# The first image's front by halves, with part of the second image's spectral convolution ahead of its last convolution block

## The chip, the cores and the metric

The kernel runs on the 8 NeuronCores of one Trainium2 chip, each with two of the 16 images; the cores exchange nothing. The metric is device microseconds of the slowest core; the reported time is the median of three runs. Lower is better. The profile shows the slowest core, here core 2.

## What is computed

```
x = x + L0(gn(x))      # per-channel likelihood network
x = x + L1(gn(x))      # long 2-D convolution by FFT, plus bias * x
x = x + L2(gn(x))      # selective state-space block
x = x + L3(gn(x))      # 5x5 position-dependent filter

L2:  xin, gate = W_in x ;  u = silu(causal_conv4(xin) + conv_b)
     dt, B, C = W_x u ;  delta = softplus(W_dt dt + 2 b_dt)
     h_t = exp(delta_t A) h_{t-1} + (delta_t u_t) B_t ;  y_t = C_t . h_t
     out = W_out ((y + D u) * silu(gate))
```

x is 16 x 96 x 32 x 32, so L = 1024 positions; L2 has 192 inner channels in two halves of 96 and 16 states. Group norm has groups of 3 channels.

## The kernel before

Three blocks run one after the other, each with its own program for every engine: a small setup, stage_a (L0 of both images, the filter spectrum of L1, and L1 of image 0) and stage_c (L1 of image 1, L2 and L3 of both). An engine works through its program in order; semaphores tie the engines together. TensorE, VectorE, ScalarE, GpSimd and SyncE (SP, which issues the DMAs) each have one queue.

**L1 by FFT.** An image goes through columns_transform (4 banks), spread_columns (copies from PSUM), rows_transform (8 chunks), times_spectrum (8 products, two VectorE instructions each), inverse_rows (8 pieces n, each two matmuls into a PSUM bank; n = 0 to 3 write partitions 0 to 63, n = 4 to 7 write partitions 64 to 127 of the same four banks), keep_rows (four transposes, PSUM to SBUF) and columns_back. An fp32 matmul leaves two records in the trace. In stage_a the work is dealt to steps by written lists: INVERSE_AT, KEEP_AT, BACK_AT and ADD_AT count steps k of the tail, 12 a turn. Step 12 + k of image 0's spectral convolution falls together with step k of image 1's tail (residual and statistics at k = 4, spread of the mean at 5, variance guard at 6, normalisation and transpose at 7, addition at 8).

**stage_c.** Every turn b has NSCAN = 24 steps q. In a turn, image b is scanned (24 tiles of 8 channels x 16 states), the front of image b + 1 (statistics, normalisation, causal convolution, low-rank product, step sizes of channel half 0) and the tail of image b - 1 run beside it. Turn -1 has only the front of image 0, and the second image's spectral convolution is dealt into it by CONV_ROWS, CONV_MULTIPLY, CONV_INVERSE and CONV_KEEP. The order on TensorE in turn -1: all column transforms, mean, variance, convolution of both channel halves c and both position halves h (8 records each), rows 0 and 1, low-rank products, step products, rows 2 to 7 as the products free the two spectrum banks, inverse 0 to 7. The step sizes (softplus by absolute value, exponential, logarithm and a rounding correction) run over all 1024 positions per instruction. They are split into a high part (`upper`) and a low part (`lower`, line 1851), which SP stacks into `dstk` by DMA; delta times u goes through DRAM (`write_du`, `load_du`) to be spread over the states.

**The scan's order.** In step q of turn 0, TensorE multiplies `dstk` with a selection (line 1603) into `pd[q % 2]`, ScalarE takes the exponential (line 1697), GpSimd multiplies the loaded du by B (line 1330), VectorE scans (line 1804) and multiplies by C (line 1346). At q = 0 ScalarE also computes the absolute value for channel half 1 (`absolute(b, 1)`, line 1672), which waits for both stacking pairs of half 0, and TensorE issues the step product of half 1; at q = 1 TensorE transforms image 1's kept rows back (`back`) and at q = 2 VectorE adds them. SP's order at the end of turn -1: write_du, stack(0, 0, 0), load_du 0, stack(0, 0, 1), load_du 1, 2, 3, then turn 0's loads.

The PSUM banks: `rot[0]` and `rot[1]` are the halves of pd[0], `rot[2]` and `rot[3]` those of py, `spec` those of pd[1]; `spare` has two more.

Of the kernel before, what the change touches and what calls it, by code (L numbers as in the profile page):

```python
# [24 lines left out]
F32 = mybir.dt.float32  # L25
F32R = mybir.dt.float32r
ALU = mybir.AluOpType
# [5 lines left out]
L = H * W  # L33
# [3 lines left out]
G3 = 3  # L37
# [304 lines left out]

def group_norm_signals(sem, tag):

    return {k: Signal(sem(f"{tag}_{k}")) for k in ("rows", "mean", "spread", "var", "guard", "rsqrt", "normed")}

# [21 lines left out]
def stage_a(nc, env, I):  # L368

    with ExitStack() as ctx:  # L370
# [712 lines left out]

CONV_ROWS, CONV_MULTIPLY = (13, 13, 17, 17, 17, 17, 17, 17), (14, 14, 17, 17, 17, 18, 18, 18)
CONV_INVERSE, CONV_KEEP = (18, 18, 18, 18, 20, 20, 20, 20), (20, 20, 21, 21)
ZERO_AT = 12
# [35 lines left out]
def stage_c(nc, env, I, D, out):  # L1122

    with ExitStack() as ctx:
# [48 lines left out]
        rot = [pd[0][:, 0:HALF], pd[0][:, HALF:L], py[:, 0:HALF], py[:, HALF:L]]  # L1173
        spec = [pd[1][:, 0:HALF], pd[1][:, HALF:L]]

        s_rot, s_rot_copied = sem("rotating_filled"), sem("rotating_copied")
# [5 lines left out]
        s_bc = Signal(sem("bc_spread"), 16 * 2)  # L1182
        g2 = group_norm_signals(sem, "gn2")
        g3 = group_norm_signals(sem, "gn3")
        bank_full = [sem(f"bank{i}_full") for i in range(SPARE)]
        bank_read = [sem(f"bank{i}_read") for i in range(SPARE)]
        s_ln = Signal(sem("softplus_ln"), 2)
        s_delta = Signal(sem("delta_done"), 2)
        s_hi = Signal(sem("hi_done"), 2)
        s_lo = Signal(sem("lo_done"), 2)  # L1190
        s_stk = [Signal(sem(f"stacked{j}"), 2 * 16 * 2) for j in range(2)]
# [17 lines left out]
        s_sums = [Signal(sem("sums_copied_dve")), Signal(sem("sums_copied_act"))]  # L1209
        stored = Signal(sem("c_stored"), 16)  # L1210
        ready = sem("c_ready")
        front_chain = sem("front_chain")
        tail_chain = sem("tail_chain")
        act_chain = Signal(sem("c_act_chain"), 8)
        late_chain = sem("late_chain")
        FRONT_LINKS, TAIL_LINKS, LATE_LINKS = 6, 3, 3

# [149 lines left out]

        @block.sync
        def _(sp):
            def stack(b, c, j):  # L1370

                wait(sp, s_lo, b, c + 1)
# [13 lines left out]
            def store(d):  # L1386

                for k in range(2):
                    wait(sp, s_sums[k], d, 1)
                    sp.dma_start(out[d][:, k * SB * C // 2:(k + 1) * SB * C // 2], sums[:, k * SB * C // 2:(k + 1) * SB * C // 2]).then_inc(stored.sem, 16)  # L1390

            def write_du(b, par, c):

                wait(sp, s_delta, b, c + 1)
                sp.dma_start(D["du"][par, c], sv[:]).then_inc(s_duw.sem, 16)

            def load_du(b, par, n):
# [8 lines left out]
                src = bass.AP(D["du"].tensor, ((par * 2 + c) * DC + g * GD) * L, [[0, NS], [L, GD], [1, L]])  # L1406
                sp.dma_start(tile(b, n)[:], src).then_inc(s_du[nth % RING], 16)

            def turn(b, use, front=False, scan=False, tail=False):
                par = b % 2  # L1410
                for q in range(NSCAN):
# [7 lines left out]
                    if front:  # L1419
# [5 lines left out]
                        if q == 17:  # L1425
                            wait(sp, s_bcw, b + 1, 16)
                            for i, dst in enumerate((bst, cst)):
                                src = bass.AP(D["bc"].tensor, ((1 - par) * 2 + i) * NS * L, [[L, NS], [0, GD], [1, L]])
                                sp.dma_start(dst[1 - par][:], src).then_inc(s_bc.sem, 16)
                        if q == 21:  # L1430
# [15 lines left out]
                    if tail and not scan and q == 22:  # L1446
                        store(b - 1)
            turns(sp, turn)
            sp.wait_ge(stored.sem, stored.at(2 * B, 0))
# [4 lines left out]
        def _(t):  # L1454
# [13 lines left out]
            def inverse(n):  # L1468

                if n == 0:  # L1470
                    t.wait_ge(s_pad, 2)
                t.wait_ge(s_prod, len(CHUNKS) * (n // INV + 1))
                inverse_rows(nc, env, 1, n, rot[n % INV]).then_inc(s_rot, 1)

# [20 lines left out]
            def turn(b, use, front=False, scan=False, tail=False):  # L1495
# [95 lines left out]
                for q in range(NSCAN):  # L1591
                    if scan:
                        c, g = SCAN[q]
                        j, sel = 2 * c + g // PER_STACK, env["sel"][:, g % PER_STACK, :]
                        if q % (NSCAN // 2) in (0, 2):
                            wait(t, s_stk[j % 2], b, (c + 1) * 16 * 2)

                        if q >= 2:
                            wait_rows_free(t, b, q - 2)
                        elif b:  # L1600
                            wait_rows_free(t, b - 1, NSCAN + q - 2)
# [17 lines left out]
                    for name, h, i in products:  # L1619
                        product(name, h, i)  # L1620
                    if b < 0:

                        for n in steps_at(CONV_ROWS, q):
                            rows(n)
                        for n in steps_at(CONV_INVERSE, q):
                            inverse(n)
                        for n in range(XJ) if q == 0 else ():
                            columns(n)
                    if scan and q in DU_AT:
                        skip_term(b, DU_AT.index(q), u[par][DU_AT.index(q)])  # L1630
                    if front and q in CONV_OPENS:
# [3 lines left out]
                        conv(c, h, (0, 1))  # L1635

            turns(t, turn)

        @block.scalar
        def _(a):  # L1640
            a.wait_ge(ready, 3)
            nc.scalar.activation(ln_one[:], ones[:], ACT.Ln).then_inc(ready, 1)

            def turn(b, use, front=False, scan=False, tail=False):
# [48 lines left out]
                for q in range(NSCAN):  # L1693
# [14 lines left out]
                    if front and q == 4:  # L1708
                        deviation("var2", st2)
                    for n in range(1, XJ, 2) if b < 0 and q == 6 else []:  # L1710
                        a.wait_ge(s_xj, n + 1)
                        spread_columns(nc.scalar.copy, env, 1, n, rot[n], s_xj_copied[1])
                    if scan and q == 4:
# [40 lines left out]
                    if tail and not scan and q == 23:  # L1754
                        sums_out(a, nc.scalar.copy, b - 1, 1)

            turns(a, turn)

# [27 lines left out]
        def _(v):  # L1786
# [5 lines left out]
            v.wait_ge(ready, 4)  # L1792

            def turn(b, use, front=False, scan=False, tail=False):
                par = b % 2
                f, d = b + 1, b - 1
                fc, tc, lc = Chain(v, front_chain, FRONT_LINKS, f), Chain(v, tail_chain, TAIL_LINKS, d), Chain(v, late_chain, LATE_LINKS, b)
                xf, uf, af = x2[1 - par], u[1 - par], acc[1 - par]
# [65 lines left out]
                for q in range(NSCAN):  # L1864
# [71 lines left out]
                    if front:  # L1936
# [12 lines left out]
                        if q == 22:  # L1949
                            lower(f, 0)  # L1950
                    if b < 0:
                        for n in range(0, XJ, 2) if q == 6 else ():
                            v.wait_ge(s_xj, n + 1)
                            spread_columns(nc.vector.tensor_copy, env, 1, n, rot[n], s_xj_copied[0])
                        for n in steps_at(CONV_MULTIPLY, q):
                            multiply(n)
                        for n in steps_at(CONV_KEEP, q):
                            v.wait_ge(s_rot, INV + n + 1)
                            keep_rows(nc, z, n, rot[n]).then_inc(s_rot_copied, 1)
                if front:  # L1960
# [3 lines left out]
                if scan:  # L1964
                    assert lc.n == LATE_LINKS, lc.n

            turns(v, turn)

# [12 lines left out]
def program(nc, I, out):  # L1981
# [5 lines left out]
    with ExitStack() as ctx:  # L1987
# [26 lines left out]
        for columns, products in ((Arena(env["late"]), Arena(env["early"])), (tiles, tiles)):  # L2014
            env["xf"].append(columns.take([128, 2, CH8, G3, NF]))
            env["prod"].append([products.take([FC, CG, G3, FPAD]) for w in range(2)])
        with ExitStack() as l0:
            env["x_in"] = [l0.enter_context(nc.semaphore(f"x_in{b}")) for b in range(B)]
# [130 lines left out]
```

## Time and profile before

| | |
|---|---|
| median of 3 runs | 508.03 us (506.19 to 508.55) |
| the profiled execution, its own time | 508.55 us |
| its span (core 2); all cores | 506.8 us; 498.0 to 506.8 |
| busy: TensorE, VectorE, ScalarE, GpSimd | 371.3, 391.2, 216.3, 161.1 us |
| mean granted TensorE clock, core 2 | 0.855 of full |
| chain that ended last | VectorE 32%, TensorE 17%, issue 10%, DMA 3% |

The span runs from the first to the last instruction of a core; the own time has the launch around it. Busy times overlap, so they don't add up to the span; the chain names, for each moment, the work that the end waited for. Times of instructions are microseconds from the span's start. The granted clock is 1.00 for 2.4 GHz and 0.50 for 1.2 GHz.

### The profile page before, as it was taken

The page shows a single profiled execution, that of the slowest core. Times are in us where ns is not written, and L with a number is a line of the kernel's source. Part 1 is how long each engine was busy: PE and PEld are TensorE (multiplying, and loading weights), DVE is VectorE, ACT ScalarE, POOL GpSimd, SP SyncE. Part 2 cuts the span into 40 slices and gives each one's busy share as a digit, 9 for nine tenths or more (in the row PEclk, how much of TensorE's full clock was granted, in tenths as well). Part 3 has the DMA queues.
Part 4 walks back from the last instruction along what each step waited for, and adds up shares of the span by engine and source line. Part 5 has one row for each costly group of instructions (what it writes and reads, how often), then busy time and mean ns, then how long its engine had stood idle before and what let it go on. Part 6 is the DMA issues. An engine that isn't in the chain of part 4 may idle for free.

```text
span 506.8 us, 4197 instructions; the slowest of 8 cores (498.0 to 506.8 us)
## 1 busy us (share of the span) xinstructions
PE 371.3 (73%) x1354; PEld 163.5 (32%) x1354; DVE 391.2 (77%) x454; ACT 216.3 (43%) x281; POOL 161.1 (32%) x97
## 2 busy tenths in 40 slices
PE   1409999878792899674588863669547989868976
PEld 1108533224231532221133210223135535425633
DVE  3775776869847405639999999879999999953995
ACT  3343779947200428154925883266743121301000
POOL 0470001000100000047465565073646793940000
PEclk9999999979886599955979976669667798979999
DMA  4760060400000003297079772593596951000600
GB/s 82 164 155 3 0 153 5 113 2 0 0 0 3 1 0 92 61 232 175 24 191 220 164 179 70 112 235 90 124 213 156 242 120 43 1 0 0 202 15 31
DMA packets 17342, 46.52 MB, mean 92 GB/s; under 512 B 5115, under 2 KB 6841, under 8 KB 17197
## 3 DMA queue, kind: packets, MB, share of 16 engines
q1 hardware_dynamic: 17321, 46.26, 39.0%
q8 instruction: 11, 0.18, 0.2%
q14 instruction: 10, 0.08, 0.1%
HBM read 30.45 MB, written 2.62 MB: 65 GB/s over the span
## 4 chain that ended last, share of the span: by engine, by line
DVE 32%; PE 17%; issue 10%; DMA 3%; ACT 3%; SPq 1%; POOL 1%; DVEq 0%; ACTq 0%; POOLq 0%
DVE delta_rows L1804 14%; DVE late L1290 5%; PE spare L1502 5%; DMA late<-du_scratch 3%; DVE late L1346 3%; PE ysum L1587 2%; DVE late L1804 2%; PE delta_rows L1513 1%; DVE early L1851 1%; PE ysum L175 1%; PE delta_rows L153 1%; PE ysum L1491 1%; ACT delta_rows L1697 1%; PE delta_rows L175 1%; PE delta_rows L1603 1%
## 5 line engine op out<-in xcount | busy, mean ns | idle before, releaser
L1330 POOL TENSOR_TENSOR late<-late,early 128x1024 f32<-128x1024 f32 x48 | 101.2, 2116 | 94.8 <-DMA late<-du_scratch 94.3
L1804 DVE TENSOR_TENSOR_SCAN delta_rows<-delta_rows,late 128x1024 f32<-128x1024 f32 x42 | 96.1, 2287 | 16.7 <-POOL late L1330 15.7
L1697 ACT ACTIVATE delta_rows<-delta_rows,w_nega 128x1024 f32<-128x1024 f32 x48 | 52.2, 1087 | 103.5 <-PE delta_rows L1603 103.2
L1603 PE MATMUL delta_rows<-dstk,w_sel 96*128 96x512 f32 x96 | 47.3, 581 | 50.9 <-DVE late L1346 38.9
L1346 DVE TENSOR_TENSOR late<-delta_rows,early 128x1024 f32<-128x1024 f32 x42 | 51.4, 1224 | 1.3
L1603 PEld LDWEIGHTS delta_rows<-dstk,w_sel 96*128 96x128 f32 x96 | 19.2, 237 | 84.8 <-DVE late L1346 50.7
L1491 PE MATMUL ysum<-late,w_ysel 128*32 128x512 f32 x192 | 41.5, 780 | 2.9 <-DVE late L1346 2.9
L1290 DVE TENSOR_TENSOR late<-late 128x768 f32<-128x768 f32 x35 | 40.5, 1197 | 0.0
L1587 PE MATMUL spare<-late,w_eye 128*128 128x384 f32 x100 | 36.8, 511 | 3.2 <-DVE late L1290 3.0
L1502 PE MATMUL spare<-early,w_wconv 96*96 96x512 f32 x64 | 31.4, 640 | 2.8 <-ACT early L1732 1.4
L579 DVE SCALAR_TENSOR_TENSOR early<-early,late,h 96x512 f32<-96x512 f32 x24 | 17.7, 737 | 16.3 <-ACT early L806 16.2
L1346 POOL TENSOR_TENSOR late<-late,early 128x1024 f32<-128x1024 f32 x6 | 15.3, 2551 | 45.5 <-DVE late L1804 45.5
L892 PE MATMUL h<-early,late 128*96 128x512 f32 x48 | 28.8, 686 | 0.6 <-DVE late L568 0.6
L1587 PE MATMUL ysum<-late,w_eye 128*128 128x384 f32 x76 | 26.0, 494 | 4.0 <-DVE late L1862 4.0
L899 PE MATMUL h<-early,late 96*96 96x512 f32 x48 | 26.8, 642 | 2.5 <-DVE early L579 2.5
L759 POOL TENSOR_TENSOR late<-late 96x1 f32<-96x1 f32 x4 | 2.2, 554 | 82.5 <-DVE late L631 82.5
L1290 POOL TENSOR_TENSOR late<-late 128x768 f32<-128x768 f32 x15 | 25.2, 1690 | 3.9 <-DVE late L1909 3.9
L1587 PEld LDWEIGHTS spare<-late,w_eye 128*128 128x128 f32 x100 | 19.4, 198 | 16.8 <-DVE late L1290 5.3
L161 DVE TENSOR_TENSOR late<-delta_rows,late 120x372 f32<-120x372 f32 x16 | 7.6, 539 | 20.0 <-PE delta_rows L153 19.9
L806 ACT ACTIVATE early<-h,late 96x512 f32<-96x512 f32 x24 | 16.3, 678 | 15.5 <-PE h L892 15.3
L587 DVE SCALAR_TENSOR_TENSOR late<-t,late,h 96x512 f32<-96x512 f32 x24 | 17.7, 739 | 2.7 <-ACT t L813 2.5
L813 ACT ACTIVATE t<-h,late 96x512 f32<-96x512 f32 x24 | 16.3, 679 | 7.1 <-PE h L899 6.7
(233 smaller groups left out, 621.0 us busy)
## 6 DMA issues: line engine op xcount, KB each, us to landing
late<-du_scratch SPq DMA_DIRECT2D x48, 512.0 KB, 9.3
dstk<-early SPq DMA_DIRECT2D x16, 192.0 KB, 4.0
early<-late SPq DMA_DIRECT2D x21, 128.0 KB, 2.4
late<-late SPq DMA_DIRECT2D x4, 567.0 KB
early<-bc_scratch SPq DMA_DIRECT2D x4, 512.0 KB, 6.8
late<-late SPq DMA_DIRECT2D x4, 504.0 KB, 5.4
du_scratch<-early SPq DMA_DIRECT2D x4, 384.0 KB, 3.1
late<-late SPq DMA_DIRECT2D x2, 697.5 KB, 6.9
```

What stands on the lines that cost most here:

```text
L579: nc.vector.scalar_tensor_tensor(out=u2[k % 2][:], in0=t2[k % 2][:], scalar=env["tanh_f"][:, 3 + s:4 + s], in1=h2[k % 2][0:C], op0=ALU.mul ...
L892: nc.tensor.matmul(h2[k % 2][0:C], env["w2"][:, s, :], tin[par][side][:, s, half(h)], start=True, stop=True).then_inc(s_h2.sem, 1)
L899: nc.tensor.matmul(h3[k % 2][:], env["w3"][:, s, :], u2[k % 2][:], start=True, stop=True).then_inc(s_h3.sem, 1)
L1290: return engine.tensor_tensor(tapped[(d * TAPS + n) % NP][:].rearrange("p (s h g) -> p s h g", s=SB, h=HEADS), xs[:, dj, di:di + SB, :].re ...
L1330: engine.tensor_tensor(tile(b, q)[:], tile(b, q)[:], bst[par][:], ALU.mult).then_inc(s_dbu.sem, 1)
L1346: engine.tensor_tensor(tile(img, q)[:], state(img, q)[:], cst[par][:], ALU.mult).then_inc(s_hc[k].sem, 1)
L1491: mm = nc.tensor.matmul(py[p, half(h)], env["ysel"][:, g % 4, :], tile(b, 3 * r + i)[:, half(h)], start=False, stop=(g % 4 == 3))
L1502: mm = nc.tensor.matmul(use.bank(f"conv{c}", h)[0:DC, :], env["wconv"][:, k, c * DC:c * DC + DC], seq[:, h * HALF + k:h * HALF + k + HALF] ...
L1587: mm = nc.tensor.matmul(inv_sum(d, k), env["eye128"][:], tapped[(d * TAPS + n) % NP][:, k * SB * C // 2:(k + 1) * SB * C // 2], start=Fals ...
L1603: mm = nc.tensor.matmul(pd[q % 2][:, half(h)], sel, dstk[j][:, half(h)], start=True, stop=True)
L1697: nc.scalar.activation(pd[q % 2][:], pd[q % 2][:], ACT.Exp, scale=env["nega"][:, c * NG + g:c * NG + g + 1]).then_inc(s_da.sem, 1)
L1804: nc.vector.tensor_tensor_scan(state(img, q)[:], pd[q % 2][:], tile(img, q)[:], 0.0, ALU.mult, ALU.add).then_inc(s_h.sem, 1)
```

## The change

1. In stage_a the second half of image 0's inverse (n = 4 to 7) and all that follows moves from steps 14 to 16 to steps 17 to 20, that is beside k = 5 to 8 of image 1's tail.
2. In stage_c turn -1 is gone. Each engine has a `prologue()` in its place, with an order of its own, in which the front of image 0 is computed in two halves of 512 positions, each with its own waits. Mean and variance stand between the column transforms. TensorE's order: convolution (0, 0), (1, 0), (0, 1), low product and step product of half 0, rows 0 to 3, convolution (1, 1), low and step product of half 1, rows 4 to 7, inverse.
3. The positive part and the "plus one" of the step sizes move from ScalarE to VectorE, in halves; the rounding correction works in another tile.
4. The inverse in stage_c waits for all eight products and alternates the partition halves within a piece (`inverse_halves`). Its first results are kept in the prologue; the first scan matmul waits for two of them.
5. SP's prologue issues load_du 0 and 1 between the two stacking pairs.

Semaphore bookkeeping (bases, names, the `stored` semaphore) changes with it and is cut here, as are helpers whose body only repeats the old instruction on a half.

```diff
-        INVERSE_AT, KEEP_AT, BACK_AT, ADD_AT = (13, 13, 13, 13, 14, 14, 14, 14), (14, 14, 15, 15), 15, 16
+        INVERSE_AT, KEEP_AT, BACK_AT, ADD_AT = (13, 13, 13, 13, 17, 17, 18, 18), (17, 17, 18, 18), 19, 20
...
+def inverse_halves(nc, env, b, n, bank):
+
+    for w in range(2):
+        for g in range(2):
+            c = CG // 2 * g + 4 * n
+            mm = nc.tensor.matmul(bank[2 * H * g:2 * H * (g + 1), 0:4 * G3 * FPAD], env["finv"][:, w, :],
+                                  env["prod"][b][w][:, c:c + 4].rearrange("p c s f -> p (c s f)"), start=(w == 0), stop=(w == 1))
+    return mm
...
# turns
-            use = BankUse(True, False, False, [0] * SPARE, spare)
-            turn(-1, use, front=True)
-            use = BankUse(True, True, False, use.after(), spare, join=True)
+            use = BankUse(True, True, False, [0] * SPARE, spare, join=True)
...
# SP
+            def prologue():
+                sp.wait_ge(f_bc, 2)
+                sp.dma_start(D["bc"][0], bc).then_inc(s_bcw.sem, 16)
+                spread_bc(0, 0)
+                sp.wait_ge(f_du, 2)
+                sp.dma_start(D["du"][0, 0], sv[:]).then_inc(s_duw.sem, 16)
+                sp.wait_ge(f_lo, 2)
+                stack(0, 0, 0)
+                load_du(0, 0, 0)
+                load_du(0, 0, 1)
+                stack(0, 0, 1)
+                load_du(0, 0, 2)
+                load_du(0, 0, 3)
...
# TensorE
+                columns(0)
+                columns(1)
+                wait(t, gf["rows"], 0, 1)
+                nc.tensor.matmul(means[0], env["gavg"][:], st2[:, 12:13], start=True, stop=True).then_inc(gf["mean"].sem, 1)
+                columns(2)
+                wait(t, gf["spread"], 0, 1)
+                nc.tensor.matmul(means[1], env["gavg"][:], st2[:, 16:17], start=True, stop=True).then_inc(gf["var"].sem, 1)
+                columns(3)
...
+                conv(0, 0)
+                conv(1, 0)
+                conv(0, 1)
+                low(0)
+                step(0)
+                for n in range(4):
+                    rows(n)
+                conv(1, 1)
+                low(1)
+                step(1)
+                for n in range(4, len(CHUNKS)):
+                    rows(n)
+                t.wait_ge(s_pad, 2)
+                t.wait_ge(s_prod, 2 * len(CHUNKS))
+                t.wait_ge(f_size, 2)
+                for n in range(INV):
+                    inverse(n)
...
+                        if b == 0 and q == 0:
+
+                            t.wait_ge(s_rot_copied, 2)
...
# ScalarE
+                spread(1)
+                wait(a, gf["var"], 0, 1)
+                nc.scalar.activation(st2[:, 17:18], means[1], ACT.Sqrt, bias=eps[:, 0:1]).then_inc(gf["guard"].sem, 1)
+                spread(3)
+                silu(0, 0)
+                silu(1, 0)
+                silu(0, 1)
+                low(0)
+                absolute(0)
+                silu(1, 1)
+                exponential(0)
+                low(1)
+                absolute(1)
+                exponential(1)
+                logarithm(0)
+                logarithm(1)
+                upper(0)
+                upper(1)
...
# VectorE
+                gn_statistics(nc, ch, gf, x2[0], st2)
+                spread(0)
...
+                spread(2)
+                positive(0)
+                for n in range(4):
+                    multiply(n)
+                one_more(0)
+                rounding(0)
+                positive(1)
+                one_more(1)
+                rounding(1)
+                multiply(4)
+                sizes(0)
+                sizes(1)
+                times_u(0)
+                times_u(1)
+                multiply(5)
+                lower(0)
+                lower(1)
+                for n in range(6, len(CHUNKS)):
+                    multiply(n)
+                for n in range(INV):
+                    v.wait_ge(s_rot, n + 1)
+                    keep_rows(nc, z, n, rot[n]).then_inc(s_rot_copied, 1)
```

## Rows read from the trace of the kernel before

**Rows 1.** The chain of work that ended last: start, duration (us), engine, what, line.

```profile
163.81 2.85 PE delta_rows L131 x8
...
171.85 16.59 PE spare L1502 x32
...
189.69 3.57 PE spare L1532 x8
...
211.18 1.11 DVE early L1851
...
226.67 2.31 DVE delta_rows L1804
```

**Rows 2.** Timeline, end of the first stage: start, duration, engine, line, operation; in brackets idle before.

```profile
139.08 1.59 PE L153 MATMUL spectrum_bank<-late 128*120 128x372 f32 x2 [0.23 <-DVE early L161]
...
140.60 10.47 PE L175 MATMUL h<-early,late 120*64 120x384 f32 x32
...
141.10 0.98 DVE L161 TENSOR_TENSOR early<-spectrum_bank,late 120x372 f32<-120x372 f32 x2
...
147.24 0.58 DVE L182 STREAM_TRANSPOSE early<-h 128x384 f32<-128x384 f32 x1 [5.16 <-PE h L175]
...
148.53 0.58 DVE L182 STREAM_TRANSPOSE early<-h 128x384 f32<-128x384 f32 x1 [0.71 <-PE h L175]
...
151.62 0.65 DVE L504 TENSOR_TENSOR late<-late 96x512 f32<-96x512 f32 x1
...
155.15 0.20 DVE L353 BATCH_NORM_AGGREGATE late<-late 96x2 f32<-96x12 f32 x1
...
155.27 1.19 DVE L683 STREAM_TRANSPOSE early<-logits 96x1024 f32<-96x1024 f32 x1
...
158.15 0.48 PE L912 MATMUL spectrum_bank<-late,w_gavg 96*96 96x1 f32 x2 [2.35 <-DVE late L625]
...
159.49 0.81 DVE L636 TENSOR_SCALAR late<-x,late 96x1024 f32<-96x1024 f32 x1 [0.67 <-POOL late L759]
```

**Rows 3.** TensorE by 2 us stretches: length, busy, granted clock, DMA share, GB/s.

```profile
134.00:136.00 2.00, 1.06 (x5) 1.00 0.00 0
136.00:138.00 2.00, 2.00 (x7) 0.54 0.00 0
...
142.00:144.00 2.00, 2.00 (x6) 0.75 0.00 0
...
176.00:178.00 2.00, 2.00 (x5) 0.72 0.00 0
...
220.00:222.00 2.00, 2.00 (x4) 0.50 1.04 231
```

**Rows 4.** Timeline of the first image's front.

```profile
178.17 0.68 ACT L1732 ACTIVATE early<-spare,w_perd 96x512 f32<-96x512 f32 x1 [3.58 <-PE spare L1502]
...
191.57 0.57 ACT L1742 COPY early<-spare 32x512 f32<-32x512 f32 x1 [2.41 <-PE spare L1532]
...
194.59 1.07 PE L1537 MATMUL spare<-early,w_wz 6*96 6x512 f32 x2 [0.31 <-ACT early L1743]
...
196.51 5.86 DVE L161 TENSOR_TENSOR late<-delta_rows,late 120x372 f32<-120x372 f32 x12 [5.50 <-PE delta_rows L153]
...
204.06 1.28 DVE L1835 SCALAR_TENSOR_TENSOR early<-early 96x1024 f32<-96x1024 f32 x1
```

**Rows 5.** Timeline, the first stage's matmuls into three groups of 32 partitions.

```profile
124.06 1.06 PE L906 MATMUL logits<-late 96*32 96x512 f32 x6
```

**Rows 6.** Timeline from the stacking to tile 1, and the page's list of DMA issues.

```profile
212.31 0.55 SPq L1374 DMA_DIRECT2D dstk<-early  x1
...
222.66 0.68 ACT L1672 ACTIVATE early<-spare,w_bdt 96x512 f32<-96x512 f32 x1 [3.80 <-DMA dstk<-early]
...
224.96 1.08 ACT L1697 ACTIVATE delta_rows<-delta_rows,w_nega 128x1024 f32<-128x1024 f32 x1
...
late<-du_scratch SPq DMA_DIRECT2D x48, 512.0 KB, 9.3
```

More of the change, by code:

```diff
@@ L340, in mlp_tiles, with group_norm_signals @@
     return tiles
-def group_norm_signals(sem, tag):
-    return {k: Signal(sem(f"{tag}_{k}")) for k in ("rows", "mean", "spread", "var", "guard", "rsqrt", "normed")}
+def group_norm_signals(sem, tag, names=("rows", "mean", "spread", "var", "guard", "rsqrt", "normed")):
+    return {k: Signal(sem(f"{tag}_{k}")) for k in names}
 def gn_statistics(nc, ch, g, src, st):
@@ L1182, in stage_c @@
         s_bc = Signal(sem("bc_spread"), 16 * 2)
-        g2 = group_norm_signals(sem, "gn2")
-        g3 = group_norm_signals(sem, "gn3")
+        gf = group_norm_signals(sem, "gn2_first", ("rows", "mean", "spread", "var", "guard"))
+        g2 = group_norm_signals(sem, "gn2", ("rows", "spread", "normed"))
+        for signal in g2.values():
+            signal.base = -1
+        g3 = group_norm_signals(sem, "gn3", ("rows", "spread", "normed"))
         bank_full = [sem(f"bank{i}_full") for i in range(SPARE)]
         bank_read = [sem(f"bank{i}_read") for i in range(SPARE)]
[L1187 to L1190, printed above, removed]
+        s_ln, s_delta, s_hi, s_lo = (Signal(sem(n), 2, -1) for n in ("softplus_ln", "delta_done", "hi_done", "lo_done"))
+        f_conv, f_silu, f_low, f_dt, f_bc, f_step = (sem(f"first_{n}") for n in ("conv", "silu", "low", "dt", "bc", "step"))
+        f_abs, f_exp, f_one, f_ln, f_size, f_du, f_hi, f_lo = (sem(f"first_{n}") for n in ("abs", "exp", "one", "ln", "size", "du", "hi", "lo"))
+        f_normed, f_chain = sem("first_normed"), sem("first_chain")
         s_stk = [Signal(sem(f"stacked{j}"), 2 * 16 * 2) for j in range(2)]
@@ L1370, in stack @@
             def stack(b, c, j):
-                wait(sp, s_lo, b, c + 1)
+                if (b, c) != (0, 0):
+                    wait(sp, s_lo, b, c + 1)
                 rows = slice(j * STACK, j * STACK + STACK)
@@ L1390, in store, with spread_bc @@
                     sp.dma_start(out[d][:, k * SB * C // 2:(k + 1) * SB * C // 2], sums[:, k * SB * C // 2:(k + 1) * SB * C // 2]).then_inc(stored.sem, 16)
+            def spread_bc(b, par):
+                wait(sp, s_bcw, b, 16)
+                for i, dst in enumerate((bst, cst)):
+                    src = bass.AP(D["bc"].tensor, (par * 2 + i) * NS * L, [[L, NS], [0, GD], [1, L]])
+                    sp.dma_start(dst[par][:], src).then_inc(s_bc.sem, 16)
             def write_du(b, par, c):
@@ L1425, in turn @@
                         if q == 17:
[L1426 to L1429, printed above, removed]
+                            spread_bc(b + 1, 1 - par)
                         if q == 21:
@@ L1447, in turn @@
                         store(b - 1)
+            prologue()
             turns(sp, turn)
@@ L1468, in inverse, with prologue, conv, low @@
             def inverse(n):
[L1470 to L1473, printed above, removed]
+                inverse_halves(nc, env, 1, n, rot[n]).then_inc(s_rot, 1)
+            def prologue():
+                columns(0)
[6 more added lines that the diff above has]
+                columns(3)
+                def conv(c, h):
+                    t.wait_ge(f_normed, h + 1)
+                    if h:
+                        t.wait_ge(f_silu, c + 1)
+                    for k in range(KCONV):
+                        mm = nc.tensor.matmul(spare[c][0:DC, :], env["wconv"][:, k, c * DC:c * DC + DC],
+                                              seq[:, h * HALF + k:h * HALF + k + HALF], start=(k == 0), stop=(k == KCONV - 1))
+                    mm.then_inc(f_conv, 1)
+                def low(h):
+                    t.wait_ge(f_silu, 2 * h + 2)
+                    t.wait_ge(s_xj_copied[h], 4)
+                    for c in range(2):
+                        mm = nc.tensor.matmul(pd[0][0:2 * NS + RANK, half(h)], env["wbc"][:, c, :], u[0][c][:, half(h)], start=(c == 0), stop=(c == 1))
+                    mm.then_inc(f_low, 1)
+                def step(h):
+                    t.wait_ge(f_dt, h + 1)
+                    t.wait_ge(f_bc, h + 1)
+                    nc.tensor.matmul(pd[0][0:DC, half(h)], env["wz"][C:C + RANK, 0:DC], dt[:, half(h)], start=True, stop=True).then_inc(f_step, 1)
+                conv(0, 0)
[15 more added lines that the diff above has]
+                    inverse(n)
@@ L1620, in turn @@
                         product(name, h, i)
[L1621 to L1628, printed above, removed]
                     if scan and q in DU_AT:
@@ L1709, in turn @@
                         deviation("var2", st2)
-                    for n in range(1, XJ, 2) if b < 0 and q == 6 else []:
-                        a.wait_ge(s_xj, n + 1)
-                        spread_columns(nc.scalar.copy, env, 1, n, rot[n], s_xj_copied[1])
                     if scan and q == 4:
@@ L1950, in turn @@
                             lower(f, 0)
[L1951 to L1959, printed above, removed]
                 if front:
```

76 lines of the change are left out of this document (71 added, 5 removed).

## The prediction

> **What bounds the kernel now.** I read the chain of work that ended last first [rows 1]. From 163.8 to about 211 us it is almost only TensorE: the second image's column transforms (2.85 us for the first eight records), then 16.59 us for the whole causal convolution of the first image, then the low-rank product (3.57), then the inverse transform. Only at 211.18 does a VectorE instruction (the low parts of the step sizes, line 1851) close the front. Then come the stacking DMAs and the du loads, and from 226.67 the scans, which belong to VectorE for most of the rest. So the front is a latency chain, and what moves the scan of tile 1 (226.67) moves the end one for one, since VectorE works on from there.
>
> The timeline of the end of the first stage [rows 2] shows a second place. TensorE runs the inverse of image 0 without pause from 140.60 for 10.47 us. VectorE ends its last product at 142.08 and then stands 5.16 us in front of the first transpose (147.24), as the transposes are queued ahead of image 1's tail, which starts only at 151.62.
>
> The clock rows [rows 3] say which matmul price holds: 1.2 GHz from about 136.2 (0.54 of full in 136 to 138) to 143.0 (0.75 in 142 to 144), 2.4 GHz from 177.1 (0.72 in 176 to 178), and 1.2 again by 220. A record of 512 columns costs 0.86 us low and 0.43 high (16.59 us for 32 is a mix).
>
> **The change, part by part.**
> *A. Image 0's second inverse half moves behind image 1's statistics.* VectorE goes on at 142.1 at once; the block from 151.62 to the aggregate's end at 155.35 takes 3.73, so it ends at 145.8. TensorE finishes the first 16 inverse records at 140.60 + 2.4 (3.75 records low) + 12.25 x 0.32 = 146.9; 0.32 is the transposes' spacing, 1.29 for four records [rows 2]. The mean's matmul 0.5 [rows 2], two inverses 2.6, variance 0.5, two inverses 2.6: 153.1, transpose 0.58: 153.7. GpSimd's power is done by then. From the normalisation (159.49) to the next stage's first matmul (163.81) are 4.3 us: 158.0. The transpose and addition of image 0 (1.19 and about 1.25) now come last: 160.4. **Gain 3.4 us**, 3.0 to 3.8.
>
> From here I use the old time axis, the next stage's start kept at 163.81.
>
> *B. Statistics between the column transforms.* Mean and variance slip between the column groups, and the normalisation is in halves (0.4 for the first). Last column group 169.2 to 170.5, convolution from 170.5 instead of 171.85. TensorE is then busy without a gap from 169.2. In the first stage it was so from 139.08 and the clock rose at 143.0 [rows 2, 3]: 3.9 later. Here that gives 173.1 to 173.8, against 177.1: 1.7 us less of low-clock surcharge. First block done at 175.7, against 178.1 [rows 4]. The next two, 3.44 each: 182.6.
>
> *C. The low-rank product and step matmul of half 0 ahead of the last convolution block.* Low product 1.72, two ScalarE copies of 0.57 which TensorE now awaits, step 1.07 [rows 4]: 186.5. ScalarE's absolute value 0.68 and VectorE's positive part 0.7 go ahead of the products: 187.9. A product of one chunk costs 5.86/6 = 1.0 on VectorE [rows 4]; with two PSUM tiles, rows 2 and 3 wait for products 0 and 1, so TensorE is free for the last block at 191.0. It has worked about half of the 6.5 us since 184.3. In 134 to 136 it was busy 1.06 of 2 us and just behind 136 its clock was low [rows 3]. **I take one fall here**, and a rise during the last block: 3.44 + 1.7 = 5.1, done at 196.1. Bounds: 194.4 with no fall, 198 with all of it low. The Trainium skill (TensorE: Matmul & The Clock Gate, "A second HAM failure mode: psum-queue depth-cycling") tells of short idles between groups of matmuls bringing the clock down; by that rule this order is a cost of 1.7 or more, and without it the last block ends at 194.4. The 134 to 136 row agrees.
>
> *D. From there to the step sizes.* Silu 0.7, low product 1.8, two copies 1.2, step 1.07, absolute value 0.68: 201.6. Then VectorE in order: positive 0.75, plus one 0.45, rounding 0.7, product 4 1.0, sizes of both halves 2.8, times u 1.35, product 5 1.0, low parts 1.35 (halves of the 1.28 of line 1835 [rows 4], plus 0.04 each): 9.4. ScalarE's exponential, table load and logarithms (3.2) are covered by the first four. Low parts done at 211.0, against 212.3 [rows 1]. Bounds 209.3 and 213.0.
>
> *E. From the low parts to the scan of tile 1.* Before: 226.67 - 212.3 = 14.4. SP now issues two du loads ahead of the second stacking pair, not one. A load is 512 KB and the engines moved 231 GB/s [rows 3, 6]: the pair lands 2.2 later. ScalarE waits for it before the absolute value of channel half 1 (222.66, 10.35 after the stacking began), and the exponential of tile 1 is queued behind (224.96 + 1.08) [rows 6]. So: 10.35 + 2.2 + 2.3 + 1.1 = 15.95. If the DMA shares its engines otherwise, the pair is as early as before, and tile 1 waits for the other path: products 6 and 7 (2.0), inverse, scan matmul 1.2, exponential 1.1, scan 2.3, times C 1.25.
>
> *F. The inverse.* All of it now lies between product 7 and the first scan matmul, where TensorE had long stood idle, so it begins at 1.2 GHz. Alternating output partitions 0 to 63 and 64 to 127: six records to three groups of 32 output rows took 1.06 us where six in series take 2.56 [rows 5], and I take two at a time here: 16 slots, 5.1 high, 10.2 low, about 7.7 with a rise midway. The Trainium skill (TensorEngine Tiling, "Key Properties") says that tiles work in parallel; by it 16 slots, against 32 in series. The trace agrees with 1.06. F then gives 2.0 + 7.7 + 1.2 + 1.1 + 2.3 + 1.25 = 15.6, just under E's 15.95, plus 2.5 if the clock stays low.
>
> Sum: 211.0 + 16.0 = 227.0 against 226.67: **+0.3** in this stage, **-3.4** from A: -3.1. The front by halves shortens VectorE's part and hands it back in waits and the inverse. The removed front turn's other work (u, bc write and spread) is the same; the bc spread, 5 us later, is over before the first load. The profiled execution took 508.55 (span 506.8), 0.5 above the median of 508.03. Span 503.7, own time 505.4, median **504.9**.
>
> **Rivals.**
> 1. *As summed, one fall of the clock*: 504.9 (503.6 to 506.0). Chance 0.45. For it: 134 to 136 in rows 3; against: within that stretch itself the clock was still full.
> 2. *The clock stays high through the last block*, its rise not later than 173.8: D ends at 209.3, -1.7 more: 503.2, down to 501.8 with A at its best. Chance 0.2.
> 3. *The last block runs low throughout, or the inverse runs low throughout*: +2 to +2.5: 507.2 (506 to 508.5). Chance 0.24. For it: the rise at 143.0 came behind 3.9 us of unbroken work, and here the last block starts after a half-idle stretch.
> 4. *Slower: the inverse in series ahead of the first scan matmul.* If the alternation doesn't overlap, 32 records cost 5.1 (eight low) + 24 x 0.32 = 12.8: F becomes 20.7 and the sum 231.7, +5.0 - 3.4 = +1.6; all low, 20.5, it is +9. It decides over 2.5 slower once the inverse takes longer than about 14 us. 509.6 to 517. Chance 0.11. Against it: rows 5; for it: in the old order only neighbours of different halves overlapped, if at all.
>
> **Numbers.** A difference of 0.5% (2.5 us, bound 505.5 and 510.6) is about what a measurement of this kernel can tell. Faster: 0.3 of case 1's 0.45, 0.2 of case 2, 0.03 of case 3: 0.53. Slower: 0.08 of case 4. Same: 0.39. The range from 501.8 to 508.5 holds cases 1 to 3 without their tails. Case 1's own range is 503.6 to 506.0.
>
> **What would show it.** A: the gap before line 182's transpose in the first stage gone, the next stage's first matmul near 160.4. B: convolution 6.7 us after it, first block in 5.2 us instead of 6.2. C: granted clock dropping between the third and last block. D: low parts done 47 us after the stage's first matmul (48.5 before). E: scan of tile 1 at 63.2 after it (62.9 before). F: inverse in about 8 us. The prediction is wrong if the end of the first stage doesn't move, if the clock doesn't fall before the last block, or if the scan of tile 1 waits for something not named here.

## The result

The whole change took 503.36 us (median of 10 runs, 501.86 to 504.93) against 506.26 us (504.92 to 508.55): a ratio of 0.9935, 95% interval 0.9911 to 0.996. The forecast was 504.9 against 508.03 (0.994); as absolute times, 503.36 lies just under case 1's own range, but the kernel before was 1.8 us lower this time too. Measured again on another chip, the ratio was 0.9957 (0.9928 to 0.9986). The shown execution has a span of 501.6 us on its slowest core, core 3.

The eight cores of one execution reach the next stage up to 6 us apart (158.5 to 164.8 us before, 155.7 to 161.3 after), so I compare stretches, as medians of eight cores, read from each core's timeline: end of the last product of the first stage to the next stage's first matmul; and, counted from that matmul, the end of the low parts, the scans of tiles 0 and 1, and of tile 2.

| | product to first matmul | low parts done | scan 0 | scan 1 | scan 2 |
|---|---|---|---|---|---|
| before | 21.4 | 48.4 | 59.0 | 62.6 | 71.4 |
| after | 17.9 | 47.2 | 58.8 | 63.3 | 71.3 |

So the last stretch of the first stage gave 3.5 us, and the new front gave nothing: 1.1 us at the low parts, lost again by the scan of tile 1, which comes 0.8 later, while that of tile 2 is on time.

The end of the first stage in the timeline after (start, duration, engine, line, operation; in brackets idle before):

```profile
142.07 0.99 DVE L161 TENSOR_TENSOR early<-spectrum_bank,late 120x372 f32<-120x372 f32 x2
...
142.97 0.68 DVE L514 TENSOR_TENSOR late<-late 96x512 f32<-96x512 f32 x1
...
148.34 0.15 DVE L633 COPY late<-spectrum_bank 96x1 f32<-96x1 f32 x1 [1.61 <-PE spectrum_bank L922]
...
149.78 0.58 DVE L192 STREAM_TRANSPOSE early<-h 128x384 f32<-128x384 f32 x1 [0.97 <-PE h L175]
...
154.05 0.58 DVE L192 STREAM_TRANSPOSE early<-h 128x384 f32<-128x384 f32 x1 [0.71 <-PE h L175]
...
159.53 1.22 DVE L695 TENSOR_TENSOR x<-x,early 96x1024 f32<-96x1024 f32 x1
...
161.25 2.85 PE L131 MATMUL delta_rows<-late 96*128 96x186 f32 x8 [5.39 <-POOL early L1895]
```

The 5.16 us of [rows 2] in front of the first transpose are gone: VectorE goes from the product (142.07) straight to image 1's tail (142.97), and its waits for the inverse are 0.7 to 1.1 us each. The longest wait that is left, 1.61 us, is for the mean's matmul, which stands behind the first 16 inverse records on TensorE. From 143.06 to 161.25 are 18.2 us; the same stretch before was 21.7.

The front, same view; these rows answer to [rows 4] and [rows 6]:

```profile
167.85 13.86 PE L1520 MATMUL spare<-early,w_wconv 96*96 96x512 f32 x24
...
174.87 0.68 ACT L1731 ACTIVATE early<-spare,w_perd 96x512 f32<-96x512 f32 x1 [4.17 <-PE spare L1520]
...
184.90 1.06 PE L1536 MATMUL delta_rows<-early,w_wz 6*96 6x512 f32 x2 [1.35 <-ACT early L1737]
...
190.06 3.60 PE L1520 MATMUL spare<-early,w_wconv 96*96 96x512 f32 x8
...
194.43 1.91 PE L1529 MATMUL delta_rows<-early,w_wbc 96*38 96x512 f32 x4 [0.77 <-ACT early L1731]
...
199.70 0.75 DVE L1938 TENSOR_SCALAR early<-delta_rows,w_bdt 96x512 f32<-96x512 f32 x1 [2.20 <-ACT early L1742]
...
207.22 1.28 DVE L1970 TENSOR_TENSOR early<-early 96x512 fp32r<-96x512 f32 x2
...
210.41 5.31 PE L185 MATMUL delta_rows<-late 120*64 120x384 f32 x16 [1.46 <-issue]
...
218.23 0.74 PE L1687 MATMUL delta_rows<-dstk,w_sel 96*128 96x512 f32 x2
...
221.22 0.68 ACT L1806 ACTIVATE early<-spare,w_bdt 96x512 f32<-96x512 f32 x1 [1.12 <-DMA dstk<-early]
...
223.52 1.09 ACT L1831 ACTIVATE delta_rows<-delta_rows,w_nega 128x1024 f32<-128x1024 f32 x1
...
224.70 2.30 DVE L2017 TENSOR_TENSOR_SCAN delta_rows<-delta_rows,late 128x1024 f32<-128x1024 f32 x1 [0.94 <-ACT delta_rows L1831]
```

The last convolution block starts at 190.06, 4 us behind the step product of half 0, and runs at the price of the high clock (3.60 for eight records). The scan of tile 1 waits 0.94 us for ScalarE, whose absolute value waited for the stacking DMA. TensorE by 2 us (length, busy, clock, DMA share, GB/s), beside [rows 3]:

```profile
174.00:176.00 2.00, 2.00 (x6) 0.86 0.00 0
...
184.00:186.00 2.00, 1.10 (x3) 1.00 0.00 0
186.00:188.00 2.00, 1.41 (x4) 1.00 0.00 0
188.00:190.00 2.00, 1.55 (x4) 1.00 0.00 0
190.00:192.00 2.00, 2.00 (x6) 1.00 0.00 0
...
196.00:198.00 2.00, 0.64 (x2) 1.00 0.00 0
198.00:200.00 2.00, 2.00 (x4) 0.61 0.29 66
```

The clock rises at 174.6 (0.86 is 0.28 of the slice low), stays at 2.4 GHz through 184 to 192 and falls only at 198.4. And two pieces of the chain that ended last (start, duration, what):

```profile
212.36 8.79 DMA dstk<-early
...
224.70 2.31 DVE delta_rows L2017
```

A stacking pair behind two du loads is now on the chain for 8.79 us; before, a du load stood in its place (8.31 us from 216.18).

### The profile page after: what moved, and what is told of

The parts are those of the page before. It is cut to its first block, busy times and chain, and to the rows that moved or that the text cites. A ratio compares the mean times of both kernels' runs of the same rounds, so it can differ in the third digit from the quotient of the medians.

```text
span 501.6 us, 4212 instructions; the slowest of 8 cores (493.8 to 501.6 us)
## 1 busy us (share of the span) xinstructions
PE 372.6 (74%) x1354; PEld 161.1 (32%) x1354; DVE 390.5 (78%) x464; ACT 214.8 (43%) x281; POOL 162.0 (32%) x97
## 4 chain that ended last, share of the span: by engine, by line
DVE 32%; PE 16%; issue 9%; ACT 4%; DMA 4%; SPq 2%; POOL 0%; DVEq 0%; ACTq 0%; POOLq 0%
DVE delta_rows L2017 13%; DVE late L1302 6%; PE spare L1520 3%; PE ysum L1668 2%; DVE late L1358 2%; PE ysum L1572 2%; DMA late<-du_scratch 2%; DMA dstk<-early 2%; DVE late L2017 2%; PE spare L1583 1%; PE delta_rows L1687 1%; ACT delta_rows L1831 1%; DVE early L2064 1%; DMA late<-late 1%; PE spare L1668 1%
## 5 line engine op out<-in xcount | busy, mean ns | idle before, releaser
L1572 PE MATMUL ysum<-late,w_ysel 128*32 128x512 f32 x192 | 43.9, 822 | 2.9 <-DVE late L1358 2.9
L1668 PE MATMUL spare<-late,w_eye 128*128 128x384 f32 x100 | 35.2, 493 | 3.7 <-DVE late L1302 3.5
L902 PE MATMUL h<-early,late 128*96 128x512 f32 x48 | 28.8, 685 | 0.6 <-DVE late L578 0.6
L1668 PEld LDWEIGHTS ysum<-late,w_eye 128*128 128x128 f32 x76 | 14.0, 190 | 15.6 <-DVE late L2075 7.1
L1520 PE MATMUL spare<-early,w_wconv 96*96 96x512 f32 x32 | 17.5, 708 | 0.0
```

The costliest lines, as they stand in the source:

```text
L902: nc.tensor.matmul(h2[k % 2][0:C], env["w2"][:, s, :], tin[par][side][:, s, half(h)], start=True, stop=True).then_inc(s_h2.sem, 1)
L1520: mm = nc.tensor.matmul(spare[c][0:DC, :], env["wconv"][:, k, c * DC:c * DC + DC], seq[:, h * HALF + k:h * HALF + k + HALF], start=(k == 0 ...
L1572: mm = nc.tensor.matmul(py[p, half(h)], env["ysel"][:, g % 4, :], tile(b, 3 * r + i)[:, half(h)], start=False, stop=(g % 4 == 3))
L1668: mm = nc.tensor.matmul(inv_sum(d, k), env["eye128"][:], tapped[(d * TAPS + n) % NP][:, k * SB * C // 2:(k + 1) * SB * C // 2], start=Fals ...
```

## The experiments

Kernels that were timed on one chip are compared with each other through the kernel before, which ran beside them. The ratios are to it, with 95% intervals.

**1. Part A alone.** In the kernel before:

```diff
-        INVERSE_AT, ... = (13, 13, 13, 13, 14, 14, 14, 14), (14, 14, 15, 15), 15, 16
+        INVERSE_AT, ... = (13, 13, 13, 13, 17, 17, 18, 18), (17, 17, 18, 18), 19, 20
```

> The kernel before with the four written lists of the first stage alone changed (part A). Theory 1, that A carries the whole gain and the new front brings nothing: the stretch from the last product of the first stage to the next stage's first matmul falls from 21.4 to 17.9 us (median of the cores), the rest stays, and the time is 0.9930 of before (-3.5 us), as fast as the whole change or a little faster. Theory 2, that the front by halves carries part of it: -1.5 us or less. Theory 3, that the old front loses what A gains, since its clock rises later: the scan of tile 1 comes more than 1 us later behind the stage's first matmul than the 62.6 us of before.

0.992 (0.9891 to 0.9949). Product to first matmul 18.2 us; low parts 48.5 and scan of tile 1 63.0 us behind the first matmul, 0.1 and 0.4 later than before. Theory 1 holds; the old front lost nothing that can be told.

**2. All but part A.** The same diff in reverse on the changed kernel.

> The whole change with the old lists of the first stage (so without A). Theory 1: the new front costs 0.8 us up to the scan of tile 1 and gives nothing else, so the time is within 1 us of before (0.998 to 1.002). Theory 2: at least 1.5 us faster than before. The scan of tile 1 stays at 63.3 us behind the stage's first matmul in both, the last product to first matmul returns to 21.4 us.

1.0014 (0.9982 to 1.0046). Product to first matmul 21.5, scan of tile 1 at 63.3. The new front by itself is worth nothing that can be told.

**3. The stacking pair ahead of the second load.**

```diff
                 load_du(0, 0, 0)
-                load_du(0, 0, 1)
                 stack(0, 0, 1)
+                load_du(0, 0, 1)
```

> The whole change with SP's prologue in the old order: second stacking pair ahead of the second du load. If the pair's landing behind two loads is what delays the exponential of tile 1 (part E), the low parts to the scan of tile 1 take 15.3 instead of 16.1 us, now held by the load and GpSimd's product of tile 1, and the time falls by 0.5 to 1 us against the whole change. If the DMA engines are shared evenly whatever the order, the absolute value of channel half 1 starts where it did, 12.7 us behind the first stacking DMA, and nothing moves.

0.9916 (0.9886 to 0.9945). Low parts 47.2 as in the whole change, scan of tile 1 at 62.3 us, 1.1 earlier, 3.5 behind that of tile 0 (58.8), which is the scan and the multiplication by C: no wait is left between them. The absolute value of channel half 1, which waits for the pair, starts 11.4 us behind the first stacking DMA instead of 12.7: the pair's place cost 1.1 us at the scan.

**4. The last convolution block first.**

```diff
+                conv(1, 1)
                 for n in range(4):
                     rows(n)
-                conv(1, 1)
                 low(1)
```

> The whole change with the last block of the first image's causal convolution ahead of the second image's first four row transforms on TensorE. Theory: the placement named in the change costs time: the last block then ends 3.7 us earlier, the step matmul of half 1 is 2 to 2.4 us earlier, the low parts 1.5 to 2.4 us earlier than the 47.2 us behind the stage's first matmul, and the scan of tile 1 1.5 to 2 us earlier; the time is 1.5 to 2 us under the whole change. Rival: VectorE's queue holds the front (the four products sit ahead of everything of half 1), the low parts move by under 0.5 us and the time stays.

0.9913 (0.9883 to 0.9943). Low parts 45.6 us (1.7 earlier), scan of tile 1 61.3 us (2.0 earlier). Timeline, TensorE, core 5, whose stage begins within 0.1 us of the one shown above:

```profile
185.91 3.67 PE L1520 MATMUL spare<-early,w_wconv 96*96 96x512 f32 x8
...
191.30 1.79 PE L153 MATMUL delta_rows<-late 128*120 128x372 f32 x4 [0.47 <-DVE late L161]
...
193.02 1.91 PE L1529 MATMUL delta_rows<-early,w_wbc 96*38 96x512 f32 x4
```

The block ends 4.1 us earlier, but the low product, behind row transforms 2 and 3, only 1.4 (193.02 against 194.43 in the whole change). That is most of what arrived. VectorE's queue wasn't the limit: the rival falls. The times of experiments 1, 3 and 4 (0.992, 0.9916, 0.9913) can't be told apart within their intervals, and the whole change was timed on another chip, so what experiments 3 and 4 gain is shown by the stretches and, for both together, by the time of experiment 8.

**5. The whole change again**, for the chip of 6 to 8.

> The whole change once more, unaltered, so that the next three kernels can be compared with it on one chip. 0.9935 of before, as in the first measurement; low parts 47.2 us and scan of tile 1 63.3 us behind the stage's first matmul.

0.9957 (0.9928 to 0.9986); 47.2 and 63.0 us.

**6. The inverse in the old order.**

```diff
-                for n in range(INV):
-                    inverse(n)
+                for n in range(2 * INV):
+                    mm = inverse_rows(nc, env, 1, n, rot[n % INV])
+                    if n >= INV:
+                        mm.then_inc(s_rot, 1)
```

> The whole change with the order of the old inverse (all pieces of the first half, then all of the second) in place of the alternation. If the two output halves run side by side only when they alternate (part F and rival 4), the inverse takes 12 to 13 us instead of 7.8, the scan of tile 0 comes 4 to 5 us later (63.5 behind the first matmul) and the scan of tile 1 3 to 4 us later, as only about 1 us of slack covers it: 3 to 4 us slower than the whole change. If alternation does nothing, or tile 1 waits for the stacking by more than that, nothing moves.

1.0002 (0.9977 to 1.0027), scan of tile 0 at 62.7 and of tile 1 at 66.2: 4.0 and 3.2 us later than in 5. TensorE on core 6:

```profile
209.85 5.28 PE L175 MATMUL delta_rows<-late 120*64 120x384 f32 x8 [1.46 <-issue]
...
216.26 0.54 PE L175 MATMUL delta_rows<-late 120*64 120x384 f32 x1
216.58 0.48 PE L175 MATMUL ysum<-late 120*64 120x384 f32 x1
...
221.57 0.74 PE L1689 MATMUL delta_rows<-dstk,w_sel 96*128 96x512 f32 x2
```

Eight records at the low clock take 5.28 us, where the alternating order did 16 in 5.31. From 209.85 to the scan's matmul at 221.57 are 11.7 us against 7.8 (210.41 to 218.23). Only around the change of half (216.3) do records of both halves run within each other's time. So alternation halves the time of the records, and without it the whole change can't be told from the kernel before.

**7. A clock kept high.** Nine unread matmuls behind the first stage's last, one behind each of two column groups:

```diff
+                            for _ in range(9):
+                                nc.tensor.matmul(kspare[0][0:C, 0:G3 * C], env["gavg"][:], env["w2"][0:C].rearrange("p s c -> p (s c)"), start=True, stop=True)
...
+                def idle_product():
+                    nc.tensor.matmul(spare[1][0:DC, :], env["wconv"][:, 0, 0:DC], x2[1][:, 0:HALF], start=True, stop=True)
```

> The whole change with matmuls added whose results nobody reads: nine behind the first stage's last useful matmul and one each behind the second and the third column group of the next stage. Theory, that the first 6.9 us of the causal convolution are slow only for the low clock: the clock stays at 1.00 from the first stage on, the convolution starts where it did (6.6 us behind the first matmul), its first block takes 3.5 us instead of 6.9, the low parts come 3 to 3.5 us earlier (44 us) and the scan of tile 1 as much; 3 us faster than the whole change. Rival: the clock falls between the blocks once it was high so early, and half or more of it is given back; or the added matmuls delay the end of the first stage.

0.9907 (0.9874 to 0.994), 2.5 us under 5, with intervals that just overlap. Timeline of TensorE and ScalarE, and one slice of the clock:

```profile
155.38 4.61 PE L1037 MATMUL spectrum_bank<-late,w_gavg 96*96 96x288 f32 x18
...
160.89 1.53 PE L131 MATMUL delta_rows<-late 96*128 96x186 f32 x8 [0.90 <-POOL early L1903]
...
167.22 10.55 PE L1528 MATMUL spare<-early,w_wconv 96*96 96x512 f32 x24 [0.38 <-DVE early L1990]
...
170.93 0.69 ACT L1739 ACTIVATE early<-spare,w_perd 96x512 f32<-96x512 f32 x1 [1.45 <-PE spare L1528]
```

```profile
166.00:168.00 2.00, 1.62 (x8) 1.00 0.00 0
```

The first block takes 3.7 us instead of 7.0; the low parts come at 43.8 us (3.5 earlier), the scan of tile 1 at 60.4 (2.6 earlier). The first-stage end isn't delayed (18.0, within the 17.1 to 18.2 of the cores of 5). On seven cores the clock fell at about 33.6 us behind the first matmul (194.5 on the core shown), again only behind the last block; on core 3 it fell once more before, at 178.8, the last block cost 5.1 us, and the low parts came at 46.2.

**8. Both orders together** (3 and 4).

> The last convolution block ahead of the row transforms, and the second stacking pair ahead of the second du load, together. If the two gains add: low parts at 45.6 us and the scan of tile 1 at 60.3 us behind the first matmul (61.3 and 62.3 with one each), about 3 us faster than the whole change. If the scan of tile 0 (56.4) and GpSimd's product of tile 1 hold it, 61.0 and 2.3 us.

0.987 (0.9832 to 0.9909): low parts 45.5, scans of tiles 0 and 1 at 56.4 and 59.9. The gains add up: 3.1 us at the scan of tile 1 under experiment 5, and the intervals of the two times are clear of each other.

**9. Both orders and the kept clock.**

> Both better orders (last convolution block first, stacking pair ahead of the second load) with the added matmuls that keep the clock high up to the convolution. If the gains add: low parts 42.1 us and scan of tile 1 56.5 us behind the stage's first matmul (45.5 and 59.9 without the added matmuls), 3.4 us faster than the two orders alone, about 0.980 of before. If the clock falls earlier on the denser front, half of that.

0.983 (0.9801 to 0.9859), 498.72 us against 508.2: the fastest of all. Low parts at 42.0 to 42.1 on three cores, 43.7 to 43.8 on the other five, scan of tile 1 at a median 58.5: 1.8 us of the 3.4 expected (experiment 11 is the kernel beside it). The clock tells the two groups apart. On the five it fell about 22.5 us behind the first matmul and came back within the last block, which cost 5.37 us; on the three it cost 3.67. TensorE on one of the five, core 1 (length, busy, clock, DMA share, GB/s):

```profile
176.00:178.00 2.00, 1.39 (x3) 1.00 0.00 0
178.00:180.00 2.00, 2.00 (x4) 0.67 0.00 0
```

So this is the second branch of what was expected: on a front that runs high from its start, the clock can fall ahead of the last block, and half the gain is given back.

**10. The kept clock through the inverse too**, with nine more unread matmuls.

```diff
+                idle_product(0)
                 step(1)
-                for n in range(4, len(CHUNKS)):
+                for n, after in ((4, 0), (5, 2), (6, 4), (7, 2)):
                     rows(n)
+                    for _ in range(after):
+                        idle_product(0)
```

> The same with nine more unread matmuls between the low-rank product of half 1 and the inverse, so that the inverse too runs at the high clock. With both orders the scan of tile 1 follows the scan of tile 0 without a pause (3.5 us), so the inverse is on the path now: if it runs high, it takes 5.3 instead of 7.8 us, the scan of tile 0 comes up to 2.4 us earlier and the scan of tile 1 1.5 to 2.4 us earlier than in the kernel beside it. If the added matmuls delay row transforms 6 and 7, or the du load holds tile 0, it is under 1 us.

0.9842 (0.9812 to 0.9871), not to be told from 9. Low parts 42.1 on seven cores (only on core 5 did the clock fall ahead of the last block), scan of tile 1 at 57.1. Timeline, core 0:

```profile
204.56 2.80 PE L185 MATMUL delta_rows<-late 120*64 120x384 f32 x16 [0.45 <-issue]
...
209.87 0.73 PE L1698 MATMUL delta_rows<-dstk,w_sel 96*128 96x512 f32 x2
...
212.55 2.00 POOL L1344 TENSOR_TENSOR late<-late,early 128x1024 f32<-128x1024 f32 x1 [51.63 <-DMA late<-du_scratch]
...
214.58 2.30 DVE L2028 TENSOR_TENSOR_SCAN delta_rows<-delta_rows,late 128x1024 f32<-128x1024 f32 x1 [4.02 <-POOL late L1344]
```

The inverse takes 5.3 us, but VectorE then waits 4.02 us for GpSimd, and GpSimd for the du load. In 9 it already waited 1.40 to 2.76 us there on six of eight cores: the inverse had left the path, and the load holds tile 0. The scan of tile 1 is 1.4 us earlier than in 9 because the low parts are (by 1.7, the clock having stayed high on seven cores instead of three): it follows them by 15.1 us, in 9 by 14.7, so the faster inverse gave nothing.

**11. Both orders again**, on the chip of 9 and 10.

> The two orders once more, on the chip of the two kernels above: 0.987 of before, scan of tile 1 at 59.9 us.

0.9881 (0.9844 to 0.9917), scan of tile 1 at 60.3.

## Where the prediction held and where it failed, step by step

The time and the path came out as forecast. By the prediction's own signs, though, it is wrong in one place, for it said that it is wrong "if the clock doesn't fall before the last block", and in the whole change it didn't. Measured on core 3, counted from the first matmul (161.25), beside the prediction's times less 163.81:

| step | predicted | measured |
|---|---|---|
| A: product to first matmul, change | -3.4 | -3.5 (medians) |
| B: convolution starts | 6.7 | 6.6 |
| B: its first block done | 11.9 | 13.6 |
| C: step product of half 0 done | 22.7 | 24.7 |
| C: last block starts | 27.2 | 28.8 |
| C: last block done | 32.3 | 32.4 |
| D: absolute value done | 37.8 | 38.4 |
| D: low parts done | 47.2 | 47.2 |
| E: scan of tile 1 | 63.2 | 63.4 |
| F: inverse takes (to the next matmul) | 7.7 | 7.8 |

**A** was right in mechanism and size, and experiments 1 and 2 show that it is the whole gain.

**B failed in one term**: "here that gives 173.1 to 173.8, against 177.1: 1.7 us less of low-clock surcharge". The clock rose at 174.6, 13.3 us behind the stage's first matmul, where before it was 177.1, 13.3 as well. The step took 3.9 us of unbroken work from 139.08 on, in the first stage, for what would happen here. But there TensorE had been at work since 134.94, and the 0.23 us ahead of 139.08 [rows 2] were its only gap; and here it worked from 161.25 on with hardly a gap (at least 1.95 us of every 2 from 162 to 174), and the rise still took 13.3 us. Over the eight cores it came 11.8 to 13.3 us behind the first matmul. What places it within that is open. Experiment 7 shows the price of the low clock in this block: 3.3 us.

**C failed in the other direction**: "I take one fall here". On all eight cores the clock fell only behind the last block, from 192 on, and the block cost 3.6 us, not 5.1. From 184 to 190 TensorE was busy 1.10, 1.41 and 1.55 of 2 us and the clock stayed at 1.00; it fell behind 0.64 of 2 in 196 to 198. The first block's +1.7 and the last block's -1.5 cancelled, so D and E came out right by luck, on a path whose clock I had wrong twice. What was measured is no fall and a late rise; case 2, no fall and an early rise, would have needed both.

The fall that I took does exist, though. The kernels of experiments 2, 3, 5 and 6 have the same front on TensorE up to the last block. With the whole change that makes 40 cores, and on six of them (three in experiment 2, one in 3, two in 6) the clock fell in this place. Core 6 in experiment 2 (TensorE by 2 us, then its timeline):

```profile
184.00:186.00 2.00, 1.91 (x5) 0.99 0.00 0
186.00:188.00 2.00, 1.47 (x3) 0.50 0.00 0
```

```profile
190.25 4.87 PE L1520 MATMUL spare<-early,w_wconv 96*96 96x512 f32 x8
```

On these six the clock had also risen early, 10.5 to 11.1 us behind the first matmul, nearer to the 9.3 to 10.0 of the sum than the others; the last block cost 4.9 to 5.0 us, and the low parts came at 48.4 to 48.7 us, 1.2 to 1.5 behind the 47.2 of most others. So the early rise with one fall, case 1 in its mechanism, is the rarer and slower course of the same front. By the Trainium skill (TensorE: Matmul & The Clock Gate, "A second HAM failure mode: psum-queue depth-cycling"), short idles between groups of matmuls can bring the clock down; the traces agree on these six cores and not on the other 34. What decides between them is open.

**D**: 6.0 us instead of 5.5 from the last block to the end of the absolute value, then 8.8 instead of 9.4 to the low parts.

**E**: the order of the du loads cost about what was named. The absolute value that waits for the pair starts 12.7 us behind the first stacking DMA, where 10.35 + 2.2 was forecast; 1.1 us of it reaches the scan of tile 1 (experiment 3). The path was the one that the prediction took, the stacking (VectorE waits 0.94 us for it after the scan of tile 0).

**F and rival 4**: alternating works as taken. The rival's mechanism is right for a kernel without alternation, and its price somewhat high: inverse 11.7 instead of 12.8, scan of tile 1 later by 3.2 instead of 4.7, time level with the kernel before instead of 1.6 over it. The Trainium skill's sentence on tiles in parallel (TensorEngine Tiling, "Key Properties") agrees with 16 records in 5.31 us against eight in 5.28.

**What the prediction didn't name**: it took the scan of tile 1 to move the end one for one. The scan of tile 1 is 0.8 later, but tile 2 is on time. The addition of image 1 on VectorE between them took a median of 2.56 us before and 1.68 after (1.34 to 2.68 by core). The traces say what sets its length. On all 16 cores it ends 1.08 us behind the GpSimd product that ran when it started, here on core 3 at 229.72, and the next product takes 2.98 instead of 2.00 (timeline, GpSimd's instructions one at a time):

```profile
227.72 2.00 POOL L1342 TENSOR_TENSOR late<-late,early 128x1024 f32<-128x1024 f32 x1 [0.71 <-DMA late<-du_scratch]
229.45 1.34 DVE L2147 TENSOR_TENSOR x<-x,early 96x1024 f32<-96x1024 f32 x1
229.68 2.98 POOL L1342 TENSOR_TENSOR late<-late,early 128x1024 f32<-128x1024 f32 x1
```

The 11 other kernels show the same, and where no product runs at its start (six cores), the addition takes 1.22 us. Before, a median of 1.48 us of the running product was left at the addition's start, after it 0.60. So a scan that came later met a product nearer its end, and 0.9 us came back.

The title's placement, row transforms ahead of the last block, is a loss of 1.7 to 2.0 us in the stretch by itself (experiment 4), which the prediction had inside term C and didn't price alone.

## What to carry to other kernels

Look for an engine that stands in its own queue before work it could do: moving a waiting transpose behind ready work gave all the gain here, with one line of the diff. A front rewritten in finer pieces gains only what its successors can take: price the DMA order and the next wait together with it. When a forecast of the sum is right, check each term; two clock terms were wrong here and cancelled. And look at all cores of more than one kernel before a clock term is called settled: the same order of work ran with the fall on six cores and without it on 34.

## What the runs showed of the hardware

Unread matmuls in an idle stretch of 5 us kept TensorE at 2.4 GHz into the next stage and brought the scan of tile 1 2.6 us earlier (experiment 7). Two matmuls of 64 output columns each, to different partition halves, run at the price of one when they alternate (16 records in 5.31 us at the low clock) and almost in series when they don't (11.7 us for all against 7.8). At the start of the next stage TensorE worked for 13.3 us with hardly a gap before the clock rose. The fp32 addition of image 1 on VectorE, where it starts while GpSimd runs a product, ends 1.08 to 1.14 us behind that product, on all 98 cores where one ran. A stacking pair queued behind one du load instead of two gave the scan of tile 1 1.1 us.
